# A recommendation network (DLRM) on one core: weight splits in quarters, a new order of features, Gram and third layer, and turned blocks written contiguously

**Profile.** How to read it: one execution, slowest core, us unless ns; L and a number is a source line. 1 busy time by engine, 2 the same in 40 slices (tenths; PEclk the granted TensorE clock), 3 DMA queues, 4 the chain that set the end, 5 groups by cost and what they waited for, 6 DMA issues and landing times.

```text
span 194.8 us, 4217 instructions
## 1 busy us (share of the span) xinstructions
PE 167.2 (86%) x1772; PEld 129.1 (66%) x1772; DVE 86.8 (45%) x128; ACT 52.0 (27%) x79; POOL 107.5 (55%) x111
## 2 busy tenths in 40 slices
PE   6699969495498457688999999799999989999983
PEld 6436436384486235476788887678888868888982
DVE  2614278058898911207326331723632641531422
ACT  0052566252145710121203322211343030211114
POOL 3778777788887877777777777777720000000000
PEclk9856999969879965599999999999999999999999
DMA  2999999539979423444344543333520000000000
GB/s 49 268 236 226 319 346 358 173 93 256 389 224 251 131 45 53 54 55 62 48 54 89 119 54 54 52 53 53 155 37 0 0 0 0 0 3 0 0 0 0
DMA packets 9878, 21.23 MB, mean 109 GB/s; under 512 B 2943, under 2 KB 4486, under 8 KB 9868
## 3 DMA queue, kind: packets, MB, share of 16 engines
q0 software_dynamic: 3488, 7.30, 22.4%
q1 hardware_dynamic: 6146, 13.31, 20.8%
q10 hardware_dynamic: 234, 0.48, 1.1%
HBM read 19.51 MB, written 1.57 MB: 108 GB/s over the span
## 4 chain that ended last, share of the span: by engine, by line
PE 50%; POOL 27%; issue 9%; DVE 8%; DMA 4%; ACT 2%; DVEq 0%; POOLq 0%
POOL gathered L284 26%; PE sum_ps L726 16%; PE gram_ps L726 11%; PE gram_ps L711 5%; PE turn_ps L754 5%; DVE gram_by_sample L519 4%; PE feat_ps L698 4%; DMA gathered<-in_L_rec_emb_tables,rows 4%; PE sum_ps L737 2%; PE sum_ps L736 2%; PE sum_ps L741 2%; PE feat_ps L833 1%; DVE sums L530 1%; DVE gram L511 1%; PE gram_ps L718 1%
## 5 line engine op out<-in xcount | busy, mean ns | idle before, releaser
L284 POOL DMA_INDIRECT gathered<-in_L_rec_emb_tables,rows x104 | 105.6, 1016 | 31.9 <-issue 31.1
L726 PE MATMUL sum_ps<-w_hi,h_hi 128*128 128x512 f32 (+1 forms) x72 | 30.6, 425 | 0.0
L726 PE MATMUL sum_ps<-w_hi,h_lo 128*128 128x512 f32 (+1 forms) x72 | 28.4, 394 | 0.0
L726 PE MATMUL sum_ps<-w_lo,h_hi 128*128 128x512 f32 (+1 forms) x72 | 28.3, 393 | 0.0
L416 ACT ACTIVATE h_hi<-turn_ps 128x512 fp32r<-128x512 f32 (+1 forms) x21 | 12.1, 578 | 56.0 <-PE turn_ps L754 56.0
L698 PE MATMUL feat_ps<-ident,gathered 128*128 128x128 f32 x104 | 16.9, 298 | 8.5 <-DMA gathered<-in_L_rec_emb_tables,rows 4.6
L490 DVE TENSOR_TENSOR w_lo<-w_raw,w_hi 128x1024 fp32r<-128x1024 f32 (+1 forms) x17 | 20.1, 1217 | 5.5 <-ACT w_hi L373 5.5
L698 PEld LDWEIGHTS feat_ps<-ident,gathered 128*128 128x128 f32 x104 | 13.2, 152 | 13.5 <-DMA gathered<-in_L_rec_emb_tables,rows 5.4
L536 DVE SCALAR_TENSOR_TENSOR h_lo<-turn_ps,h_hi 128x512 fp32r<-128x512 f32 (+1 forms) x21 | 13.9, 664 | 12.2 <-ACT h_hi L416 12.2
L373 ACT ACTIVATE w_hi<-w_raw 128x1024 fp32r<-128x1024 f32 (+1 forms) x17 | 17.0, 1049 | 6.3 <-DMA w_raw<-in_L_rec_tw 6.3
L711 PE MATMUL gram_ps<-feat 128*27 128x27 f32 x1024 | 13.0, 196 | 5.2 <-issue 2.8
(11 more groups left out here) (92 smaller groups left out, 201.4 us busy)
## 6 DMA issues: line engine op xcount, KB each, us to landing
w_raw<-in_L_rec_tw SPq DMA_DIRECT2D x4, 1024.0 KB, 7.2
w_raw<-in_L_rec_tw SPq DMA_DIRECT2D x6, 512.0 KB, 5.6
gathered<-in_L_rec_emb_tables,rows POOLq DMA_INDIRECT x104, 3.5
xpart<-xpart_dram SPq DMA_DIRECT2D x3, 512.0 KB, 3.4
b<-in_L_rec_tb SPq DMA_DIRECT2D x2, 512.0 KB, 10.9
xpart_dram<-share_stage SPq DMA_DIRECT2D x2, 512.0 KB, 9.6
bw1s<-in_L_rec_bw SPq DMA_DIRECT2D x1, 512.0 KB
xpart_dram<-sums SPq DMA_DIRECT2D x1, 512.0 KB, 2.8
```

The lines of the kernel that those rows point to most:

```text
L284: pool.indirect_dma_start(out=gat[:, k, :], out_offset=None, in_=all_rows, in_offset=bass.IndirectOffsetOnAxis(ap=rows[:, col:col + 1], ax ...
L726: m = pe.matmul(dst, h[part == 2][:, k, :], w[part == 1][:, k, cols], start=step == 0, stop=step == 3 * count - 1)
```

**Timings so far.**

| what | before |
|---|---|
| time, median of 3 runs (lowest to highest) | 196.91 us (195.76 to 197.54) |
| the profiled execution: its time, its span | 196.63 us, 194.8 us |
| TensorE busy | 167.2 us, 86% |
| GpSimd busy, its first gather starts at, its last stretch of work | 107.5 us, 5.5 us, slice 30 of 40 (4.87 us each) |
| VectorE, ScalarE busy | 86.8 us, 52.0 us |
| a gather from issue to landing, median | 3.5 us |
| one half of the Gram matrices in the last loop pass (chain) | 1.23 us |
| first pass of the loop: second layer starts, last feature group turned from | 61.0 us, 80.05 us |

**Reference program.**

```python
x = dense                                  # 512 samples x 13
for w, b in bottom:                        # 13 -> 512 -> 256 -> 128
    x = relu(x @ w + b)
feats = vmap(lambda tbl, idx: tbl[idx])(emb_tables, indices)   # 26 tables of 12500 x 128
T = concatenate([x[None], feats]).transpose(1, 0, 2)           # sample, 27 features, 128
Z = einsum('bie,bje->bij', T, T)                               # the Gram matrix of each sample
x = concatenate([x, Z[:, TRIU_I, TRIU_J]], axis=1)             # 128 + 351 pairs
for w, b in top:                           # 479 -> 1024 -> 1024 -> 512 -> 256 -> 1
    x = relu(x @ w + b)                    # sigmoid in the last
```

**Change tried.**

- The lo part of every weight piece is computed by VectorE in four instructions of a quarter each instead of one (`PARTS`); waits on the count are scaled.
- The turned Gram blocks are stored column by column, so that VectorE writes them contiguously; ScalarE's read of the pairs then has a step of 33 and a step of 32 elements.
- In the loop, the features of the next chunk are spread over both halves of the second layer, the last two groups behind it; both halves of the Gram matrices follow, then the third layer, and the pairs are turned behind its step 20 of 24. ScalarE's and VectorE's work is put in the same order.
- In the head, shares, features, splits and copies change places, and the filler transposes ahead of the first turn of pairs become 26 instead of 12.

```diff
 HEAD = (4, 3, 4, 2, 4, 4, 3, 2)
-FEATURES_BEHIND = (2, 3, 4, 6)
 DMA = 16
+PARTS = 4
...
-        both, _ = new("gram_by_sample", [P, ZB, WRAP])
+        both, _ = new("gram_by_sample", [P, WRAP, ZB])
...
-        piece += [(w3h[:, k:k + 2, :], w3l[:, k:k + 2, :], w3raw[:, k:k + 2, :], w3_in[k // 2]) for k in range(0, K2, 2)]
-        piece += [(w4h[:, :, :], w4l[:, :, :], w4raw[:, :, :], w4_in)]
+        piece += [tuple(w[:, k:k + 2, :].rearrange("p k n -> p (k n)") for w in (w3h, w3l, w3raw)) + (w3_in[k // 2],)
+                  for k in range(0, K2, 2)]
+        piece += [tuple(w[:, :, :].rearrange("p k n -> p (k n)") for w in (w4h, w4l, w4raw)) + (w4_in,)]
...
                 act.wait_ge(blocks_turned, 2 * c + 2)
-                skewed = both[:, :, :].rearrange("p j i -> p (j i)")[:, 0:NF * (WRAP + 1)].rearrange(
-                    "p (j i) -> p j i", i=WRAP + 1)
-                act.activation(prs[:, :, :], skewed[:, :, 1:ND + 1], ACT.Copy).then_inc(pairs_read, 1)
+                blocks = both[:, 1:2, 0:1]
+                skewed = bass.AP(blocks.tensor, blocks.offset, [list(blocks.ap[0]), [ZB + 1, NF], [ZB, ND]])
+                act.activation(prs[:, :, :], skewed, ACT.Copy).then_inc(pairs_read, 1)
...
+            cut(W2 + 3)
             gram_out(0)
-            cut(W2 + 3)
             head_features(4)
+            head_features(6)
             cut(W2 + 4)
             cut(W2 + 5)
-            head_features(6)
             cut(W2 + 6)
+            cut(W2 + 7)
             pairs(0)
-            cut(W2 + 7)
...
             with act.Fori(0, CHUNKS - 1) as c:
                 bottom_feature(c + 1)
-                for g in range(0, NG, 2):
-                    features(c + 1, g)
+                features(c + 1, 0)
+                features(c + 1, 2)
+                relu_hi(h2h[:, 0:4, :], 0, 2 * c + 2)
+                features(c + 1, 4)
+                features(c + 1, 6)
+                relu_hi(h2h[:, 4:8, :], 1, 3 * c + 2)
                 gram_out(c + 1)
-                second_out(c, c + 1)
+                pairs(c + 1)
                 relu_hi(h3h[:, :, :], 1, 3 * c + 3)
                 relu_hi(h1h[:, 0:4, :], 0, 2 * c + 3)
                 relu_hi(h1h[:, 4:8, :], 1, 3 * c + 4)
-            second_out(CHUNKS - 1)
+            relu_hi(h2h[:, 0:4, :], 0, 2 * CHUNKS)
+            relu_hi(h2h[:, 4:8, :], 1, 3 * CHUNKS - 1)
...
-                dve.tensor_tensor(piece[i][1], piece[i][2], piece[i][0].bitcast(F32), ALU.subtract).then_inc(w_lo, 1)
+                hi, lo, raw = piece[i][0:3]
+                n = hi.shape[-1] // PARTS
+                for part in range(PARTS):
+                    cols = slice(part * n, (part + 1) * n)
+                    dve.tensor_tensor(lo[:, cols], raw[:, cols], hi[:, cols].bitcast(F32), ALU.subtract).then_inc(w_lo, 1)
...
                 for first_column, count in ((0, NF), (NF, ND)):
-                    dve.transpose(both[:, :, first_column:first_column + count].rearrange("p j i -> p i j"),
+                    dve.transpose(both[:, first_column:first_column + count, :],
                                   zs[:, 0:count, :]).then_inc(blocks_turned, 1)
...
+            share(3, stage3)
             cut(W2)
             head_features(5)
-            share(3, stage3)
             cut(W2 + 1)
...
             with dve.Fori(0, CHUNKS - 1) as c:
-                for g in range(1, NG, 2):
-                    features(c + 1, g)
+                features(c + 1, 1)
+                features(c + 1, 3)
                 dve.wait_ge(b1_in, DMA)
                 add_bias(0, 2 * c + 2, b1[:, 0:BANK])
+                relu_lo(h2l[:, 0:4, :], h2h[:, 0:4, :], 0, 2 * c + 2)
+                features(c + 1, 5)
+                add_bias(1, 2 * c + 2, b1[:, BANK:2 * BANK])
+                features(c + 1, 7)
+                relu_lo(h2l[:, 4:8, :], h2h[:, 4:8, :], 1, 3 * c + 2)
                 gram_out(c + 1)
                 turn_blocks(c + 1)
-                second_out(c, c + 1)
+                pairs(c + 1)
                 third_sums(c)
...
-            def second_and_third(c, nxt):
+            def third_layer(first, end):
+                return layer(gram_ps[0][:, :], (h2h, h2l), (w3h, w3l), slice(0, n3), range(first, end), K2)
+
+            def second_and_third(c):
+
+                nxt = c + 1
+
+                def rows(half, first, end):
+                    for k in range(first, end):
+                        if half == 0:
+                            if k == 4:
+                                pe.wait_ge(turn_lo[1], 1 + 3 * c + 1)
+                            pe.wait_ge(w_lo, PARTS * (W2 + k + 1))
+                        second_layer(half, k, k + 1)
 
                 pe.wait_ge(turn_lo[0], 1 + 2 * c + 1)
-                for k in range(K1):
-                    if k == 4:
-                        pe.wait_ge(turn_lo[1], 1 + 3 * c + 1)
-                    pe.wait_ge(w_lo, W2 + k + 1)
-                    second_layer(0, k, k + 1)
-                    if nxt is not None and k in FEATURES_BEHIND:
-                        pair = FEATURES_BEHIND.index(k)
-                        features(nxt, 2 * pair)
-                        features(nxt, 2 * pair + 1)
-                if nxt is not None:
-                    gram(nxt, 0)
-                    pe.wait_ge(sum_read[0], CHUNKS + 2 * c + 2)
-                    turn(0, sums[:, 0:BANK], 2 * c + 1)
-                    second_layer(1, 0, 2)
-                    gram(nxt, 1)
-                    second_layer(1, 2, 7)
-                    turn_pairs(nxt)
-                    second_layer(1, 7, 8)
-                else:
-                    second_layer(1, 0, 4)
-                    pe.wait_ge(sum_read[0], CHUNKS + 2 * c + 2)
-                    turn(0, sums[:, 0:BANK], 2 * c + 1)
-                    second_layer(1, 4, 8)
-                pe.wait_ge(w_lo, W3 + 4)
-
-                pe.wait_ge(gram_act, c + 1 if nxt is None else c + 2)
-                pe.wait_ge(turn_lo[0], 1 + 2 * c + 2)
-
-                def third_layer(first, end):
-                    if nxt is not None:
-                        return layer(gram_ps[0][:, :], (h2h, h2l), (w3h, w3l), slice(0, n3), range(first, end), K2)
-                    for j in range(2):
-                        third_half(j, first, end)
-
-                third_layer(0, 4)
+                rows(0, 0, 3)
+                features(nxt, 0)
+                features(nxt, 1)
+                rows(0, 3, 5)
+                features(nxt, 2)
+                rows(0, 5, 7)
+                features(nxt, 3)
+                rows(0, 7, 8)
+                rows(1, 0, 2)
+                pe.wait_ge(sum_read[0], CHUNKS + 2 * c + 2)
+                turn(0, sums[:, 0:BANK], 2 * c + 1)
+                rows(1, 2, 4)
+                features(nxt, 4)
+                rows(1, 4, 6)
+                features(nxt, 5)
+                rows(1, 6, 8)
+                features(nxt, 6)
                 pe.wait_ge(sum_read[1], CHUNKS + 2 * c + 2)
                 turn(1, sums[:, BANK:2 * BANK], 3 * c + 1)
-                third_layer(4, 3 * K2 // 2)
+                features(nxt, 7)
+                gram(nxt, 0)
+                gram(nxt, 1)
+
+                pe.wait_ge(w_lo, PARTS * (W3 + 4))
+                pe.wait_ge(gram_act, c + 2)
+                pe.wait_ge(turn_lo[0], 1 + 2 * c + 2)
+                third_layer(0, 3 * K2 // 2)
                 pe.wait_ge(turn_lo[1], 1 + 3 * c + 2)
-                if nxt is not None:
-                    third_layer(3 * K2 // 2, 3 * K2).then_inc(third_full, 1)
+                third_layer(3 * K2 // 2, 20)
+                turn_pairs(nxt)
+                third_layer(20, 3 * K2).then_inc(third_full, 1)
...
+            def last_second(c):
...
             features(0, 3)
             share(1)
+            share(2)
+            share(3)
             gram(0, 0)
-            share(2)
             features(0, 4)
-            share(3)
             features(0, 5)
+            features(0, 6)
             keep_warm(10, gram_ps[1])
-            features(0, 6)
             features(0, 7)
             gram(0, 1)
             for half in range(2):
                 pe.wait_ge(sum_read[half], CHUNKS)
-            keep_warm(12, turn_ps[0])
+            keep_warm(26, turn_ps[0])
             turn_pairs(0)
             keep_warm(4, turn_ps[0])
-            pe.wait_ge(w_lo, W1 + 3)
+            pe.wait_ge(w_lo, PARTS * (W1 + 3))
             first_and_last(0, None)
             with pe.Fori(0, CHUNKS - 1) as c:
-                second_and_third(c, c + 1)
+                second_and_third(c)
                 first_and_last(c + 1, c)
-            second_and_third(CHUNKS - 1, None)
+            last_second(CHUNKS - 1)
...
```

More of the change, by code:

```diff
@@ L460, in _ @@
             cut(W4)
-            def second_out(c, nxt=None):
-                relu_hi(h2h[:, 0:4, :], 0, 2 * c + 2)
-                if nxt is not None:
-                    pairs(nxt)
-                relu_hi(h2h[:, 4:8, :], 1, 3 * c + 2)
```

(94 more changed lines are left out.)

**After the run.** The kernel now needs 4.3% less time.

The changed kernel took 188.94 us (median of 4 runs, 186.73 to 193.12) against 196.49 us before; the ratio is 0.957, 95% interval 0.947 to 0.968. The prediction was 187.5 us. Medians here count every run; the ratios leave out the longer runs of a kernel.

A forecast was written before the change was run, and what follows sets the result against it. TensorE was taken to bound the loop, with GpSimd's gathers the next limit. Last features at about 146 us, plus 4.5, 35.24 and 1.8 us, gave 187.5 us, range 184 to 192.5; faster 0.90, same 0.05, slower 0.05.

The forecast's parts named there:

- the sum: Whole run: loop's last features at about 146 us, plus 4.5, 35.24 and 1.8 us, making 187.5 us.
- Work covers the gathers' wait of 4.6 us: First loop pass: the last two feature groups behind 24 second-layer matmuls, some 5.6 us, which cover TensorE's wait for rows.
- The low clock: TensorE from 70 to 84 us: clock 0.54, work almost double; lasting through the second layer, part of a 199 us slower case.
- The loop loses about 2.1 us of waits for the pairs and gains about 1 us a pass of new ones: Loop: third layer before the pairs' turn removes about 2.1 us; last features and bias right ahead of a wait add 1.
- Quarters save GpSimd some 3 us and cost VectorE some 8: Splits: gathers' excess of some 7 us falls by 3; VectorE pays 0.45 us a piece, 8 us over 17 pieces.
- GpSimd is the next limit, with the last group of the run at 146.5 us: Gathers: GpSimd 105.6 us busy, 31.9 idle from 5.5 us on, 3.5 landing; last group no earlier unless gathers quicken.
- The second term: From the loop's last features to the end: Gram and four third-layer steps 4.5 us, then 35.24 us.

**Why the prediction was right in the sum and wrong about the shares.**

The time (188.94 us, a second series 186.28) lies about the predicted 187.5, and the direction was right. The main cause of the gain: in the first pass of the loop the embedding rows of the next chunk arrive late, and the kernel before did the second half of its second layer and the rest of the pass behind them. The change does that half ahead of the rows and lets the rows come sooner. In the kernel before the last rows were turned at 80.05 us and the second chunk's first layer began at 99.60; in the changed kernel, in the second of its two profiles, at 76.83 and 89.18. From there to the end both need about the same, 95.2 and 95.6 us.

- "Work covers the gathers' wait of 4.6 us." This was said of the last two feature groups, which the new order puts behind the second half of the second layer. The step had the right place and the wrong mechanism. With the new order alone the wait was still 4.7 us, and yet the kernel took 189.44 us instead of 195.96. TensorE got to the wait earlier and stood there as long. What the order shortens is the way behind the last rows: 11.58 us to the next first layer, not 19.55. Of these 8.0 us, 27 matmuls make some 6.2 us (the 24 of the second half and the last three of the first, 0.23 us each); the rest is two turns of sums, the pairs' wait of 0.6 us and the low clock, less a new wait of 0.65 us.
- The low clock was named as a cost. In the kernel before the granted clock was 0.54 from 70 to 84 us, so mostly at the lower of its two levels (1.2 of 2.4 GHz), among waits of TensorE of 1.5, 1.7 and 3.1 us. The same stretch ran at 1.00 in the changed kernel, 0.88 with the order alone and 0.89 with the quarters alone. Matmuls of the second layer came every 0.43 us at the lower level and every 0.23 us at the higher. How much of the gain is the clock's own was not separated by a run. An estimate: of the way behind the last rows 2.9 us fell to the lower level (80.05 to 82.92 us), so it can hold at most 1.4 of those 8.0 us.
- "The loop loses about 2.1 us of waits for the pairs and gains about 1 us a pass of new ones." The new ones were sized well: 0.46 us for the bias and 0.65 for the last features in each pass. In the later passes they took the whole saving: the third pass took 31.5 us after the change (31.4 before), the second 33.2 (32.9).
- "Quarters save GpSimd some 3 us and cost VectorE some 8." Both terms were mis-sized. With quarters alone the gathers were 5.7 us shorter in all: undisturbed a gather took 0.94 us, beside whole splits up to 1.97, beside quarters mostly 1.04. The cost was put at 0.45 us a piece and came to 0.21 (five pieces in 6.82 us, not 5.76), some 3.6 us over 17 pieces, because short instructions overlap in part: the durations of 418 ns that the profile shows come every 0.34 us. TensorE, which was to feel 2 to 3 us of it, waited 2.7 us instead of 1.7 for VectorE's copy behind the splits.
- "GpSimd is the next limit, with the last group of the run at 146.5 us." It was not. In the second profile of the changed kernel the last gather was issued by 137.6 us, and TensorE turned those rows at 144.6 us without waiting for them. Within the loop, rows were waited for in the first pass alone, in every kernel measured; from there TensorE's own passes of 33.2 and 31.5 us set the pace. The sum had 146 us for the last features, taken from the gathers, and 39.7 us from there to the end. The second term was right (40.2 measured). That the first came close is luck: what it was worked out from did not bind, and TensorE, for its own reasons, got there at 144.6 us in this profile and at 151.1 in the other.
- Not foreseen: the parts of the change stand in for one another. By the medians the order alone saved 6.5 us, the quarters alone 4.7 (interval 1.4 to 6.4), both 7.4; with the order put back the changed kernel still took 189.57 us, with the splits whole again 189.55. Each takes late rows off the end of the same pass, and once that is done TensorE itself is late: with both it no longer waits for rows, and turns the last features at 77.06 us, not at 74.53 as with the quarters alone.
- What the new head and the contiguous blocks add was not taken apart by a run, nor were the two run without order and quarters, and their size is uncertain. With the new order and whole splits they brought nothing (189.55 us with them, 189.44 without). On top of order and quarters, in one series the full change took 186.28 us against 188.53 with order and quarters alone (intervals of the ratio 0.935 to 0.952 and 0.958 to 0.968, both to the same runs of the kernel before), while its first series (188.94 us, 0.947 to 0.968) shows no difference. In the profiles the first chunk's first layer began at 48.22 us instead of 51.41, but half of that was given back (the second chunk's at 89.18 instead of 90.78): ScalarE's feature copy waited behind a weight split whose load landed at about 62.2 us, and TensorE stood 3.8 us for it. In that profile this load is the next limit of the first pass; no run moved it.
- VectorE's contiguous blocks cost it 1079 and 568 ns instead of 1881 and 978, and ScalarE's read of the pairs took 857 ns instead of 507: 0.86 us less a chunk. It shows in the later passes of the old order, 0.6 to 0.9 us each, where TensorE otherwise waits 0.4 to 1.0 us for the pairs, and not in those of the new one, where the third layer covers the chain.

The Trainium skill, page "SBUF — State Buffer", section "SBUF: two separate sides", says that a VectorE instruction with two SBUF inputs and a GpSimd operation that reads SBUF lock each other out of a shared port pair, each for its whole length, and that the descriptors of a DMA issued from GpSimd are written on GpSimd itself. By that rule a gather, which takes its row numbers from SBUF, would be held for up to the length of the split it meets. The trace agrees for whole splits, shown at 1.22 us each: up to 1.0 us more. Beside quarters, shown at 0.42 us, it was mostly 0.1 us and at most 0.26 in the kernel with quarters alone; but in the changed kernel with the old order of the loop one gather took 1.5 us more beside eight quarters in a row, longer than any one of them, so short instructions are no guarantee that a gather gets through.

The Trainium skill, on the same page "SBUF — State Buffer", section "Door 1: The DMA port swizzle", says that each access that crosses to a new 16-byte line of SBUF pays a penalty. The trace agrees in direction on both sides of the blocks: the strided side slows, VectorE's write before (1881 ns against 1079) and ScalarE's read after (857 ns against 507).

**What to carry to other kernels.**

When late data ends a pass, count what still stands behind the data and not the wait: moving independent work ahead of it gains even where the wait stays as long. Two remedies for one late arrival need not add up, so measure each alone and each left out before paying for both. Where GpSimd issues gathers beside VectorE's long instructions on SBUF, short instructions cost little (0.21 us for each piece cut in four here) and mostly let the gathers through.

**What the runs showed of the hardware.**

- TensorE stopped inside the Gram matrices, rows of small matmuls, at places fixed by the program: in the head after 124 of 128 in the kernel before and in the three kernels that keep its head, after 111 in three profiles of kernels with the new one. The lengths went from 0.4 to 5.0 us, and a place could be free of it in the next run. The view of waits calls them issue, but the traces show what they go with. A DMA queue that the page lists as `instruction` moved packets of 16 KB (line below), and each of the 16 stops in the eight profiles ended 1.2 to 1.6 us after such a packet had landed; for the stop of 4.99 us the packet landed at 49.42 us and the next matmul began at 50.65. No stop stands in the second or third pass of the loop, which run the same instructions again. So TensorE most likely stood there for its next instructions; no run varied this.

The queue on the page of the changed kernel's first profile (packets, MB, share of 16 engines' span):

```profile
q8 instruction: 8, 0.13, 0.3%
```

- These stops are the likeliest reason why the changed kernel spread from 183.65 to 193.12 us. The profiled run of 193.12 us held 8.5 us of them and that of 186.67 us 2.6, which is 5.9 of their 6.5 us; for the other runs it is argued, not shown.
